# One Trainium2 kernel, four layers: the two bodies of its last feed-forward exchanged, and the end of the attention before it reordered

## The chip, the cores and the metric

The kernel runs on one core of a Trainium2 chip. The metric is the device time of one execution in microseconds (us). Before the change three runs took 574.43, 574.53 and 572.91 us; the median is 574.43. The engines are named as in the profile: PE is TensorE (PEld its weight loads), DVE is VectorE, ACT is ScalarE, POOL is GpSimd, SP is SyncE, which here only issues DMAs.

## What is computed

1024 tokens of width 512 (two batches of 512) pass four layers, each ended by a residual sum and a layer norm without weights:

```python
x = _layernorm(x + _L0_attn_ref(x, ...))    # 8 heads
x = _layernorm(x + _L0_ffn_ref(x, ...))     # silu(x w1') * (x w3'), then w2', 1792 wide
x = _layernorm(x + _L1_attn_ref(x, ...))    # within each token: 32 heads attend to 32 heads
x = _layernorm(x + _L1_ffn_ref(x, ...))     # gate, up, down with ternary weights, 1376 wide
```

In the third layer a token's scores are a 32 by 32 matrix between its own heads; in the fourth,

```python
gate = jnp.einsum('bsh,ih->bsi', x, gate_w) * gate_scale
up = jnp.einsum('bsh,ih->bsi', x, up_w) * up_scale
out = jnp.einsum('bsi,hi->bsh', jax.nn.silu(gate) * up, down_w) * down_scale
```

## The kernel before

The tokens lie in 8 tiles of 128. A product in single precision is made of two or three matmuls on numbers split into a high and a low part (`split_product`, L497 to L503): weights hi with activations hi, weights lo with activations hi, weights hi with activations lo. In the last layer the weights are ternary, so their low parts may all be zero. The kernel finds out while it runs: the weights of that layer are scanned, one number is left in `low_any`, and TensorE loads it into a register (`lo_parts`, L866). Behind the attention, TensorE's program holds the whole last feed-forward twice, `feed_forward1(True)` with the weights' low parts and `feed_forward1(False)` without them, each under a condition of its own:

```python
with pe.If(lo_parts != 0):
    feed_forward1(True)
with pe.If(lo_parts == 0):
    feed_forward1(False)
```

With this data the second body runs. The first holds 836 matmuls, the second 572; the program lies in memory in the order of the source. The other engines have one program for both cases.

All orders are written out by hand, one list of steps per engine, and an engine does its list strictly in order. Semaphores join the lists.

The last feed-forward works on 22 gate/up blocks: chunk j of 128 hidden units (11 of them) for batch b. The order `GU1` is chunks 0 to 3 for batch 0 (blocks 0 to 3), chunks 0 to 3 for batch 1 (blocks 4 to 7), and from there both batches chunk by chunk. A block (`gate_up`, L663) is two halves of 8 matmuls, gate into one PSUM bank and up into another; blocks take turns on banks 0, 1 and 2, 3. A gate half waits for the silu of the block two before (ACT), an up half for the product of the block two before (DVE). Block 4 is the first of batch 1 and waits until tiles 4 to 7 lie transposed in `xh` and `xl` (`pe.wait_ge(dve_xl, ready)`, with ready at 24). The weights come by DMA in units of 256 KB (SP), are split on POOL into a ring of 8 slots, and a slot is free again when the last block that reads it is done. Behind the blocks `down` runs, and each tile ends with residual, moments, normalisation and an output DMA.

What ends the attention for the last tiles, step by step, is a chain over all engines. For a tile s:

- `context1(s)` (L761, PE): probabilities times values, 64 small matmuls into banks 6 and 7.
- `turn_context(s)` (L1381, DVE): transposes the context out of PSUM into `cT` and takes the reciprocal of the sums. It waits for the matmuls and until POOL has read the `cT` of the tile before (`pool_z`).
- `add_context(s)` (L368, POOL): scales, and adds the residual into `z` (two buffers).
- `moments(16 + s)` (L1205, DVE): mean and variance; `shift_context(s)` (L360, POOL): the inverse deviation and the shift.
- `normalise(s)` (L1074, ACT): writes the normalised tile to `x_tok`.
- `transpose_x(2, s, bank)` (L651, PE): four transposes into PSUM; `x_hi` (L963, ACT) and `x_lo` (L1181, DVE) split them into `xh` and `xl`.

The steps of a block on ACT are `silu` and `hidden_hi`, on DVE `hidden_product` and `hidden_lo`; `hidden` is both in turn. For tiles 5, 6 and 7 the chain's steps are interleaved by hand with those of blocks 0 to 3, on PE in `feed_forward1` (L891), on ACT in the list at L1090 to L1108, on DVE in the list at L1411 to L1429. POOL does `add_context(6)`, `add_context(7)`, `shift_context(6)`, `shift_context(7)` in this order, ahead of its ninth unit of the layer's weights.

Of the kernel before, what the change touches and what calls it, by code (L numbers as in the profile page):

```python
# [31 lines left out]
TILES = T // P  # L32
# [45 lines left out]
def build(nc, xT, x, wqkv, bqkv, wo, eye, eye16, units, unit_scale, b1, ffn1_scale, out):  # L78
    with ExitStack() as ctx:
# [217 lines left out]
        def gate_up_banks(layer, k):  # L297
            return (2, 3) if k % 2 else (0, 1)
# [196 lines left out]
        def _(pe):  # L495
# [155 lines left out]
            def transpose_x(layer, t, to):  # L651
                n = layer * TILES + t
                pe.wait_ge(*normalised(n))
                if n < TB:
                    pe.wait_ge(*((act_W, 4), (dve_z, 3), (dve_z, 4), (dve_xl, 1))[n])
                if layer == 2 and t > 0:
                    pe.wait_ge(*((dve_xl, n) if t < 5 else (dve_sub, TILES) if t < 7 else (dve_cT, TILES)))
                for c in range(KC):
                    mm = nc.tensor.transpose(bank[to][:, c * P:(c + 1) * P], x_tok[:, t, c * P:(c + 1) * P], ident[:])  # L659
                mm.then_inc(pe_xT, 1)  # L660


            def gate_up(layer, k, w_lo=True, between=lambda: None):  # L663
                j, b = (GU0, GU1)[layer][k]
                kk = k + layer * len(GU0)
                u = (0, U_GU1)[layer] + 2 * j
                if j == 0:
                    ready = (0, 2 * TILES)[layer] + TB * (b + 1)
                    pe.wait_ge(dve_xl, ready)
                if k == 0 and layer == 0:  # L670
                    pe.wait_ge(act_exp, 4 * 8)
                if k == 0 and layer == 1:
                    pe.wait_ge(dve_ke, TILES)
                    pe.wait_ge(dve_qe, TILES)
                if k == 1 and layer == 1:
                    pe.wait_ge(act_ve, TILES)
                    pe.wait_ge(dve_xl, 2 * TILES + 5)
                g, up = gate_up_banks(layer, k)
                for what, psum, done, free in ((0, bank[g], pe_G, act_silu), (1, bank[up], pe_U, dve_h)):
                    pe.wait_ge(w_ready, u + what + 1)  # L680
                    if k >= 2:
                        pe.wait_ge(free, kk - 1)
                    w = ring[:, ring_index(u + what) % RING].rearrange("p s (c m) -> p s c m", c=KC)
                    cols = slice(b * N, (b + 1) * N)
                    for c in range(KC):
                        mm = split_product(psum, w[:, 0, c, :], w[:, 1, c, :] if w_lo else None, xh[:, c, cols], xl[:, c, cols],
                                           c == 0, c == KC - 1)
                    mm.then_inc(done, 1)
                    if what == 0:
                        between()  # L690
# [70 lines left out]
            def context1(t):  # L761
                pe.wait_ge(dve_prT, t + 1)
                pe.wait_ge(act_vbd, 4 * (t + 1) if t < 7 else 4 * t + 2)
                if t == 7:
                    pe.wait_ge(pool_vbd, 1)
                if t == 0:
                    pe.wait_ge(dve_xl, 2 * TILES)
                    pe.wait_ge(pool_pads, 2)
                if t:
                    pe.wait_ge(dve_cT, t)  # L770
                W = 4 * (E1 + 1)
                for s in range(8):
                    for g in range(4):
                        mm = nc.tensor.matmul(bank[6 + s // 4][32 * g:32 * g + 32, (s % 4) * W:(s % 4 + 1) * W],
                                              prT[:, 4 * s + g, :], vbd[:, 4 * s + g, :, :], start=True, stop=True,
                                              skip_group_check=True)
                mm.then_inc(pe_C1, 1)
# [88 lines left out]
            lo_parts = pe.value_load(low_any[0:1, 0:1])  # L866
# [24 lines left out]
            def feed_forward1(w_lo):  # L891
                gate_up(1, 0, w_lo)
                gate_up(1, 1, w_lo)
                transpose_x(2, 5, 4)
                context1(7)
                gate_up(1, 2, w_lo)
                transpose_x(2, 6, 5)
                gate_up(1, 3, w_lo, lambda: transpose_x(2, 7, 6))
                for k in range(4, len(GU1)):
                    gate_up(1, k, w_lo)  # L900
                down(1, lambda t: None, w_lo)

            with pe.If(lo_parts != 0):
                feed_forward1(True)
            with pe.If(lo_parts == 0):
                feed_forward1(False)


        @block.scalar
        def _(act):  # L910
# [52 lines left out]
            def x_hi(n, bk):  # L963
                act.wait_ge(pe_xT, n + 1)
                t = n % TILES
                nc.scalar.copy(xh[:, :, t * P:(t + 1) * P],  # L966
                               bank[bk].rearrange("p (c n) -> p c n", c=KC)).then_inc(act_xh, 1)

            def silu(layer, k):
                kk = k + layer * len(GU0)  # L970
                act.wait_ge(pe_G, kk + 1)
                if kk >= 2:
                    act.wait_ge(dve_h, kk - 1)
                if layer and k == 0:
                    act.wait_ge(got["fscale"], 16)
                nc.scalar.activation(sg[:, kk % 2, :], bank[gate_up_banks(layer, k)[0]], ACT.Silu,
                                     scale=fscale[:, 0:1] if layer else 1.0).then_inc(act_silu, 1)

            def hidden_hi(layer, k):
                kk = k + layer * len(GU0)  # L980
                j, b = (GU0, GU1)[layer][k]
                act.wait_ge(dve_h, kk + 1)
                nc.scalar.copy(hid(layer, j)[:, 0, b * N:(b + 1) * N], hf[:, kk % 2, :]).then_inc(act_hh, 1)  # L983
# [90 lines left out]
            def normalise(s):  # L1074

                n = 2 * TILES + s
                act.wait_ge(pool_nmr, s + 1)
                nc.scalar.activation(x_tok[:, s, :], z[:, n % 2, :], ACT.Identity, bias=nmr[:, n % 2:n % 2 + 1],
                                     scale=rstd[:, n % 2:n % 2 + 1]).then_inc(act_xn, 1)
# [19 lines left out]
            hidden_hi(1, 0)  # L1099
            normalise(6)  # L1100
            hidden_hi(1, 1)
            x_hi(2 * TILES + 6, 5)
            silu(1, 2)
            normalise(7)
            hidden_hi(1, 2)
            x_hi(2 * TILES + 7, 6)
            for k in range(3, len(GU1)):
# [4 lines left out]
        def _(dve):  # L1112
# [118 lines left out]
            def hidden_product(layer, k):  # L1231

                kk = k + layer * len(GU0)
                dve.wait_ge(act_silu, kk + 1)
                dve.wait_ge(pe_U, kk + 1)
                if kk >= 2:
                    dve.wait_ge(dve_hl, kk - 1)
                h = hf[:, kk % 2, :]
                if layer == 0:
                    tt(h, bank[gate_up_banks(0, k)[1]], sg[:, kk % 2, :], ALU.mult).then_inc(dve_h, 1)  # L1240
                else:
                    if k == 0:
                        dve.wait_ge(got["fscale"], 16)
                    nc.vector.scalar_tensor_tensor(out=h, in0=bank[gate_up_banks(1, k)[1]], scalar=fscale[:, 1:2], in1=sg[:, kk % 2, :],
                                                   op0=ALU.mult, op1=ALU.mult).then_inc(dve_h, 1)
# [129 lines left out]
            def turn_probs(t):  # L1375
                dve.wait_ge(act_E1, t + 1)
                if t:
                    dve.wait_ge(pe_C1, t)
                nc.vector.transpose(prT[:], pr[:]).then_inc(dve_prT, 1)

            def turn_context(t):  # L1381

                dve.wait_ge(pe_C1, t + 1)
                if t:
                    dve.wait_ge(pool_z, t)
                c = banks[3][:, :, 0:16 * (E1 + 1)].rearrange("p b (i e) -> p e b i", e=E1 + 1)
                nc.vector.transpose(cT[:].rearrange("p e (b i) -> p e b i", b=2), c).then_inc(dve_cT, 1)
                dve.wait_ge(dve_cT, t + 1)
                nc.vector.reciprocal(rec1[:], cT[:, E1, :]).then_inc(dve_rec, 1)
# [24 lines left out]
            turn_context(6)  # L1414
            moments(2 * TILES + 5)
            turn_probs(7)
            hidden_product(1, 0)
            turn_context(7)
            x_lo(2 * TILES + 5, 4)
            hidden_product(1, 1)  # L1420
            hidden_lo(1, 0)
            moments(2 * TILES + 6)
            hidden_lo(1, 1)
            moments(2 * TILES + 7)
            x_lo(2 * TILES + 6, 5)
            hidden(1, 2)
            x_lo(2 * TILES + 7, 6)
# [74 lines left out]
```

## Time and profile before

| | |
|---|---|
| median of three runs | 574.43 us |
| the profiled execution | 575.31 us |
| its span, first to last instruction | 573.3 us |
| PE busy | 549.3 us (96%), 3575 matmuls |
| PE weight loads | 437.1 us (76%) |
| POOL busy | 328.4 us (57%) |
| DVE busy | 312.9 us (55%) |
| ACT busy | 200.9 us (35%) |
| mean granted clock of PE | 0.988 of 2.4 GHz |

All times of rows are us from the start of the span. A busy PE says little by itself, since a matmul is counted from its start to its modelled end and one overlaps the next; where it is idle, and until which event, says more. "issue" as the end of an idle time means that no semaphore of another engine explains it. The granted clock is 1.00 at 2.4 GHz and 0.50 at 1.2 GHz.

### The profile page before, as it was taken

To read this page: it belongs to the slowest core of one execution; us is meant where nothing else is said; L and a number is where in the kernel's file an instruction comes from. 1 tells how busy PE (TensorE), PEld (TensorE's weight loads), DVE (VectorE), ACT (ScalarE), POOL (GpSimd) and SP (SyncE) were. 2 spreads that over 40 slices of the span, in tenths; PEclk is the share of its full clock that TensorE was granted. 3 is DMA by queue.
4 is the path that set the end of the run, shared out by engine and by line. 5 is a ranking of instruction groups with operands and counts; after the bars stand their busy time and mean duration, and the time that the engine had idled before them with its cause. 6 is when DMAs were issued, how large, how long until landed. Compare 5 with 4: busy or idle time off the path is not lost.

```text
span 573.3 us, 9060 instructions
## 1 busy us (share of the span) xinstructions
PE 549.3 (96%) x3575; PEld 437.1 (76%) x3576; DVE 312.9 (55%) x462; ACT 200.9 (35%) x342; POOL 328.4 (57%) x324
## 2 busy tenths in 40 slices
PE   9999989999999999999999997999996899999996
PEld 6766656788888888888888885888885678888884
DVE  5776746653554544330015678889996455544075
ACT  1477654232222222220000016668887243333000
POOL 2266401118996676576678684466565259977511
PEclk9999999999999999999999998999997999999998
DMA  8212100014446342112123124222230013322112
GB/s 281 106 55 57 38 1 2 1 35 170 145 152 196 112 127 70 43 45 67 38 77 91 54 93 100 67 57 57 65 86 20 1 37 95 106 74 66 47 55 91
DMA packets 24699, 44.12 MB, mean 77 GB/s; under 512 B 2513, under 2 KB 5842, under 8 KB 24658
## 3 DMA queue, kind: packets, MB, share of 16 engines
q1 hardware_dynamic: 20000, 34.44, 20.8%
q10 hardware_dynamic: 4658, 9.11, 4.8%
q8 instruction: 29, 0.48, 0.4%
q14 instruction: 12, 0.10, 0.1%
HBM read 37.25 MB, written 2.10 MB: 69 GB/s over the span
## 4 chain that ended last, share of the span: by engine, by line
PE 68%; issue 14%; POOL 12%; ACT 4%; DVE 2%; POOLq 0%; DVEq 0%; ACTq 0%
PE banks L498 20%; PE banks L500 19%; PE banks L502 14%; PE banks L609 3%; PE banks L567 2%; PE banks L589 2%; POOL z L375 2%; PE banks L516 2%; POOL ring L487 2%; POOL vs L382 2%; POOL cT L373 2%; POOL rstd L357 2%; POOL ring L483 1%; ACT vbd L1058 1%; PE banks L648 1%
## 5 line engine op out<-in xcount | busy, mean ns | idle before, releaser
L498 PE MATMUL banks<-xh,ring 128*128 128x512 f32 x400 | 159.1, 398 | 3.8 <-issue 3.4
L500 PE MATMUL banks<-xl,ring 128*128 128x512 f32 x400 | 157.2, 393 | 0.0
L487 POOL TENSOR_TENSOR ring<-raw,ring 128x512 fp32r<-128x512 f32 x75 | 100.2, 1336 | 5.9
L498 PEld LDWEIGHTS banks<-xh,ring 128*128 128x128 f32 x400 | 76.2, 190 | 20.5 <-issue 4.0
L500 PEld LDWEIGHTS banks<-xl,ring 128*128 128x128 f32 x400 | 76.1, 190 | 16.2 <-issue 0.5
L502 PE MATMUL banks<-xh,ring 128*128 128x512 f32 x224 | 87.2, 389 | 0.0
L483 POOL TENSOR_TENSOR ring<-raw,uscale 128x512 fp32r<-128x512 f32 x42 | 45.0, 1073 | 64.9 <-PE banks L502 51.7
L498 PE MATMUL banks<-ring,hid 128*128 128x512 f32 x184 | 71.8, 390 | 0.0
L502 PE MATMUL banks<-ring,hid 128*128 128x512 f32 x184 | 71.6, 389 | 0.0
L983 ACT CAST hid<-hf 128x512 fp32r<-128x512 f32 x46 | 28.5, 620 | 111.6 <-DVE hf L1240 74.8
L357 POOL TENSOR_TENSOR rstd<-mv,half 128x1 f32<-128x1 f32 x32 | 19.3, 603 | 80.4 <-DVE mv L1216 79.5
L1252 DVE TENSOR_TENSOR hid<-hf,hid 128x512 fp32r<-128x512 f32 x46 | 41.3, 897 | 33.1 <-ACT hid L983 33.1
L1058 ACT COPY vbd<-vT 32x128 f32<-32x128 f32 x120 | 51.3, 428 | 11.8 <-DVE vT L1364 7.1
L1240 DVE TENSOR_TENSOR hf<-banks,sg 128x512 f32<-128x512 f32 x28 | 19.3, 691 | 60.7 <-PE banks L502 47.3
L1149 DVE TENSOR_REDUCE smax<-banks 128x1 f32<-128x512 f32 x64 | 41.3, 687 | 14.8 <-PE banks L567 14.7
L502 PEld LDWEIGHTS banks<-xh,ring 128*128 128x128 f32 x224 | 42.0, 188 | 8.7
L485 POOL TENSOR_TENSOR raw<-raw,uscale 128x512 f32<-128x512 f32 x42 | 48.6, 1158 | 0.0
L1200 DVE TENSOR_TENSOR z<-banks,x_tok 128x512 f32<-128x512 f32 x16 | 11.0, 690 | 65.0 <-PE banks L502 52.1
L483 POOL TENSOR_TENSOR ring<-raw,ones 128x512 fp32r<-128x512 f32 x33 | 36.0, 1092 | 17.6 <-PE banks L500 13.1
L966 ACT CAST xh<-banks 128x512 fp32r<-128x512 f32 x24 | 13.3, 585 | 88.4 <-PE banks L659 88.4
L502 PEld LDWEIGHTS banks<-ring,hid 128*128 128x128 f32 x184 | 34.5, 188 | 7.2
L498 PEld LDWEIGHTS banks<-ring,hid 128*128 128x128 f32 x184 | 34.5, 188 | 7.1
(138 smaller groups left out, 916.8 us busy)
## 6 DMA issues: line engine op xcount, KB each, us to landing
raw<-units SPq DMA_DIRECT2D x87, 256.0 KB, 2.7
scan<-units ACTq DMA_DIRECT2D x8, 1024.0 KB, 6.2
kbd<-kT SPq DMA_DIRECT2D x32, 128.0 KB, 2.4
x_tok<-x SPq DMA_DIRECT2D x1, 2048.0 KB, 10.7
out<-x_tok SPq DMA_DIRECT2D x8, 256.0 KB, 2.0
xT<-xT SPq DMA_DIRECT2D x4, 256.0 KB, 5.2
xT<-xT SPq DMA_DIRECT2D x2, 512.0 KB, 6.3
bias<-b SPq DMA_DIRECT2D x1, 768.0 KB, 4.0
```

The source lines that it names most:

```text
L357: nc.gpsimd.tensor_tensor(rstd[:, n % 2:n % 2 + 1], mv[:, n % 2, 1:2], half[:], ALU.pow)\
L483: ins = nc.gpsimd.tensor_tensor(hi, w, by, ALU.mult)
L485: ins = nc.gpsimd.tensor_tensor(w, w, by, ALU.mult)
L487: nc.gpsimd.tensor_tensor(lo, w, hi.bitcast(F32), ALU.subtract).then_inc(w_ready, 1)
L498: nc.tensor.matmul(psum, sh, mh, start=first, stop=False)
L500: mm = nc.tensor.matmul(psum, sh, ml, start=False, stop=last and sl is None)
L502: mm = nc.tensor.matmul(psum, sl, mh, start=False, stop=last)
L983: nc.scalar.copy(hid(layer, j)[:, 0, b * N:(b + 1) * N], hf[:, kk % 2, :]).then_inc(act_hh, 1)
L1058: ins = nc.scalar.copy(to[:, :, g, j, 0:E1], vT[32 * g:32 * g + 32].rearrange("p e (s i) -> p s e i", i=4)[:, :, :, j])
L1149: nc.vector.tensor_reduce(smax[:, t, h:h + 1], bank[n % 2], AX.X, ALU.max, negate=True).then_inc(dve_max, 1)
L1240: tt(h, bank[gate_up_banks(0, k)[1]], sg[:, kk % 2, :], ALU.mult).then_inc(dve_h, 1)
L1252: tt(h[:, 1, b * N:(b + 1) * N], hf[:, kk % 2, :], h[:, 0, b * N:(b + 1) * N].bitcast(F32), ALU.subtract).then_inc(dve_hl, 1)
```

## The change

Three lists are reordered; no step is added or left out.

On PE the two bodies change places, so that the one without low parts stands right behind the first compare. Inside the body, the last context product comes ahead of the transposes of tile 5, the transposes of tile 6 go between the two halves of block 3, and those of tile 7 behind block 3. On ACT the normalisation of tile 7 comes ahead of the silu of block 2 and the split of tile 6. On DVE the last context turn comes ahead of the product of block 0, and the moments of tiles 6 and 7 each one step sooner, ahead of the low halves of blocks 0 and 1.

```diff
             def feed_forward1(w_lo):
                 gate_up(1, 0, w_lo)
                 gate_up(1, 1, w_lo)
+                context1(7)
                 transpose_x(2, 5, 4)
-                context1(7)
                 gate_up(1, 2, w_lo)
-                transpose_x(2, 6, 5)
-                gate_up(1, 3, w_lo, lambda: transpose_x(2, 7, 6))
+                gate_up(1, 3, w_lo, lambda: transpose_x(2, 6, 5))
+                transpose_x(2, 7, 6)
                 for k in range(4, len(GU1)):
                     gate_up(1, k, w_lo)
                 down(1, lambda t: None, w_lo)
 
+            with pe.If(lo_parts == 0):
+                feed_forward1(False)
             with pe.If(lo_parts != 0):
                 feed_forward1(True)
-            with pe.If(lo_parts == 0):
-                feed_forward1(False)
@@ ScalarE
             hidden_hi(1, 0)
             normalise(6)
             hidden_hi(1, 1)
+            normalise(7)
+            silu(1, 2)
             x_hi(2 * TILES + 6, 5)
-            silu(1, 2)
-            normalise(7)
             hidden_hi(1, 2)
             x_hi(2 * TILES + 7, 6)
@@ VectorE
             turn_probs(7)
+            turn_context(7)
             hidden_product(1, 0)
-            turn_context(7)
             x_lo(2 * TILES + 5, 4)
             hidden_product(1, 1)
+            moments(2 * TILES + 6)
             hidden_lo(1, 0)
-            moments(2 * TILES + 6)
+            moments(2 * TILES + 7)
             hidden_lo(1, 1)
-            moments(2 * TILES + 7)
             x_lo(2 * TILES + 6, 5)
             hidden(1, 2)
             x_lo(2 * TILES + 7, 6)
```

## Rows read from the trace of the kernel before

**Rows 1.** The waits of TensorE: engine, line, releaser; us in total, times, longest.

```profile
PE banks L659 <- ACT x_tok L1078: 3.9, 2, 2.3
...
PE banks L498 <- issue: 3.4, 1, 3.4
```

**Rows 2.** The instructions of L903 and L905, the two branches: ns min/median/max, start.

```profile
L903 PEldq COMPARE_BRANCH  x1: 3292/3292/3292, 434.3 to 434.3; - x1
...
L905 PEldq COMPARE_BRANCH  x1: 75/75/75, 437.6 to 437.6; - x1
```

**Rows 3.** Timeline of PE, 426 to 464: start us, us, instruction, idle before.

```profile
433.16 1.40 PE L774 MATMUL banks<-vbd,prT 128*32 128x68 f32 x64
437.97 0.77 PE L498 MATMUL banks<-xh,ring 128*128 128x512 f32 x1 [3.41 <-issue]
...
444.00 0.40 PE L498 MATMUL banks<-xh,ring 128*128 128x512 f32 x1
...
448.63 1.15 PE L774 MATMUL banks<-vbd,prT 128*32 128x68 f32 x64
...
455.99 0.66 PE L659 MATMUL banks<-ident,x_tok 128*128 128x128 f32 x4 [2.34 <-ACT x_tok L1078]
...
462.37 0.39 PE L498 MATMUL banks<-xh,ring 128*128 128x512 f32 x1
```

**Rows 4.** Stretches: busy us (x instructions) by engine, granted clock (PEclk), DMA.

```profile
351.00:356.00 5.00, 5.00 (x71) 4.20 (x67) 4.13 (x3) 4.88 (x11) 0.00 (x0) 0.66 0.27 66
437.00:437.50 0.50, 0.00 (x0) 0.00 (x0) 0.50 (x1) 0.30 (x1) 0.42 (x2) 0.56 0.00 0
453.50:456.00 2.50, 0.16 (x2) 0.01 (x1) 0.42 (x4) 0.87 (x2) 1.51 (x3) 1.00 0.00 0
462.30:567.70 105.40, 105.40 (x466) 86.97 (x464) 48.62 (x73) 24.23 (x37) 66.36 (x57) 1.00 0.25 73
```

**Rows 5.** Line 79, the program's end, on TensorE's sequencer: ns, start us.

```profile
L79 PEldq DRAIN  x1: 4267/4267/4267, 563.5 to 563.5; - x1
```

**Rows 6.** Timeline of GpSimd, 426 to 466.

```profile
442.30 1.54 POOL L375 TENSOR_TENSOR z<-cT,x_tok 128x512 f32<-128x512 f32 x1
```

**Rows 7.** Timeline of VectorE, 426 to 466.

```profile
449.85 0.75 DVE L1387 STREAM_TRANSPOSE cT<-banks 128x544 f32<-128x544 f32 x1 [4.37 <-PE banks L774]
...
450.90 0.63 DVE L1184 TENSOR_TENSOR xl<-banks,xh 128x512 fp32r<-128x512 f32 x1
451.45 0.74 DVE L1244 SCALAR_TENSOR_TENSOR hf<-banks,fscale,sg 128x512 f32<-128x512 f32 x1
452.10 0.82 DVE L1252 TENSOR_TENSOR hid<-hf,hid 128x512 fp32r<-128x512 f32 x1
452.84 0.68 DVE L1209 BATCH_NORM_STATS2 stats<-z 128x6 f32<-128x512 f32 x1
...
457.09 0.69 DVE L1209 BATCH_NORM_STATS2 stats<-z 128x6 f32<-128x512 f32 x1
...
458.16 0.68 DVE L1184 TENSOR_TENSOR xl<-banks,xh 128x512 fp32r<-128x512 f32 x1
```

**Rows 8.** Timeline of ScalarE, 426 to 466.

```profile
443.15 0.69 ACT L976 ACTIVATE sg<-banks,fscale 128x512 f32<-128x512 f32 x1
...
449.22 0.69 ACT L976 ACTIVATE sg<-banks,fscale 128x512 f32<-128x512 f32 x1
449.80 0.62 ACT L983 CAST hid<-hf 128x512 fp32r<-128x512 f32 x1
...
459.17 0.81 ACT L1078 ACTIVATE x_tok<-z,nmr,rstd 128x512 f32<-128x512 f32 x1 [1.31 <-POOL nmr L366]
459.89 0.60 ACT L983 CAST hid<-hf 128x512 fp32r<-128x512 f32 x1
460.73 0.59 ACT L966 CAST xh<-banks 128x512 fp32r<-128x512 f32 x1 [0.24 <-PE banks L659]
```

**Rows 9.** Timeline of TensorE, 343 to 353.

```profile
350.78 2.54 PE L755 MATMUL banks<-kbd,qT 128*32 128x128 f32 x57 [3.48 <-issue]
```


## The prediction

> **What bounds the kernel now.** I read the waits of TensorE (PE) first. Two of the three costliest lines there belong to the start of the second feed-forward: one wait of 3.4 us before a matmul of L498, for which the profile names no releaser ("issue"), and two waits for x_tok of ScalarE (ACT, L1078), 3.9 us together [rows 1]. Next the two lines of the branch: the compare of L903, whose jump leaps over the unused body, lasts 3.292 us from 434.3; the compare of L905, which falls into the body behind it, lasts 75 ns at 437.6 [rows 2]. So the nameless wait is the taken jump. The timeline of PE shows the stretch itself [rows 3]: the last but one of the context products ends at 434.56, the first gate matmul starts at 437.97, 14 matmuls stand between 437.97 and 444.00, then PE waits 2.34 us for the transposes at 455.99, and the fifth block (index 4) begins at 462.37. From there to 567.7 PE is busy 105.40 of 105.40 us, 466 matmuls, 0.226 us each, at full granted clock [rows 4]. Whatever brings the fifth block forward brings the end forward by the same amount: the weights on GpSimd (POOL) follow PE there, because a ring slot is freed by a finished block, and the tail behind the last matmul only hangs on it. The granted clock completes the picture: 0.56 at 437.0 to 437.5, at the end of the jump's pause, and still 1.00 in the pause of 453.5 to 456 [rows 4].
>
> **The jump.** In the old order the used body starts behind 3.292 and 0.075 us of compares, in the new one behind 0.075: 3.29 less [rows 2]. The first gate matmul then starts at 437.97 - 3.29 = 434.68, 0.12 behind the context's end. With no pause the clock stays at 2.4 GHz and the 14 matmuls at 0.43 become 0.226: 6.03 - 3.17 = 2.86 us less [rows 3, 4]. The jump over the unused body is now made at PE's end. Its cost there is nothing: PE's sequencer reaches the final drain at 563.5 and waits 4.267 us in it for the matmuls still queued [rows 5]; 3.292 us of jump fit beneath. Without that cover it would stand between the last matmul and the end.
>
> **The moved steps, as a ledger.** No instruction is added, removed or put on a DMA queue; SP's next weight load waits for POOL, and POOL's next unit for the fifth block. POOL's own order is unchanged, only released sooner. What I do is to let the new orders run from 434.68, with the distances from start to start of the old timeline.
> PE: blocks 0 and 1 are 32 matmuls of 0.226 us, 7.25 us, and end at 441.93 [rows 4]. The last context needs probabilities and value blocks whose steps the change does not touch and that are done by then; it runs from 441.93 and ends 1.15 later, 443.1 [rows 3]. The transposes of tile 5 follow to 443.6.
> VectorE (DVE): the moved context turn waits for PE at 443.1, but also until POOL has read the previous context: its addition ends at 442.30 + 1.54 = 443.84 [rows 6]. Nothing in the change makes that earlier, so the chain hangs here from 443.90 on. Context turn and reciprocal 1.05 -> 444.95; product of block 0 0.65 -> 445.60; x_lo of tile 5 0.55 -> 446.15; product of block 1 0.65 -> 446.80; moments of tile 6 1.07 -> 447.87; hidden_lo of block 0 0.74 -> 448.61; then moments of tile 7 [rows 7]. Tile 7's sum on POOL needs a scaling and an addition behind the reciprocal; at twice 1.54 [rows 6] that is 448.1, an estimate, so it delays nothing. From the start of such moments to the normalisation by ACT it is 457.09 to 459.17, 2.08 us [rows 7, 8] -> 450.69. In the old order this was 459.17.
> What is queued behind the moved waits: on ACT normalise(7) now stands ahead of silu(1, 2) and of x_hi of tile 6, so both wait for it; on DVE the product of block 0 stands behind the context turn, and the second half of block 2 on PE needs that product at 445.70, against 445.71 when its first half is through (that half starts at 443.89, when the silu of block 0, 443.15 + 0.69, is done [rows 8]). PE therefore loses some 0.3 us at block 2 and 0.6 at the transposes of tile 6, which fit between the halves of block 3. The transposes of tile 7 end about 452.9.
> Then the fifth block, the first to use the tokens of tiles 4 to 7, needs x_lo of tile 7: normalise 0.72 -> 451.41 silu(1, 2), 0.58 -> 451.99 x_hi of tile 6, 0.59 and a hand-off of 0.03 -> 452.61 x_lo on DVE, 0.55 -> 453.16 product of block 2, 0.79 -> 453.95 hidden_hi, 0.63 -> 454.58 hidden_lo, 0.74 -> 455.32 x_lo of tile 7, 0.69 -> 456.01 [rows 7, 8]. The next thing late is thus a new wait of PE, from 452.9 to 456.0, 3.1 us, ahead of the fifth block.
> The fifth block starts 462.37 - 456.01 = 6.36 us sooner: 3.29 and 2.86 are the jump's and its clock's, but not all of that would come through in the old order: with the old lists the same ledger has the fifth block at about 456.9, behind waits for the transposes of tiles 6 and 7. So I put 5.5 us down to the exchange of the bodies and 0.9 to the three lists.
>
> **The unknown: the clock in the new wait.** The pause of 3.48 us ahead of 350.78 and that of the jump, 3.41, brought the clock down, the one of 2.34 did not [rows 3, 4, 9]. The new one of 3.1 lies between, nearer to those that did. What a fall costs: five us at a mean clock of 0.66 from 351 to 356 are 1.70 us [rows 4]; the other cost 2.86. I take a fall, at the lower price, since the profiled execution, with both, is slower than the usual one: it took 575.31 us (span 573.3), 0.88 above the median of 574.43. Both ends (0 and 2.86) stay in the range. Sum: -6.36 + 1.70 = -4.66, that is 570.65 on the profiled execution and **569.8** against the median.
>
> **Rivals**, all against 574.43.
> The clock holds through the new wait. For it: 2.34 us held, and my 3.1 may be 0.4 too long; against it: 3.4 fell. 574.43 - 6.36 = 568.1.
> The stall is not the jump's and stays where it is, as fetching the body behind a compare that falls through. For it: no row shows a fall-through from this place. Against it: the 75 ns, and the 3.292 that begin with the compare [rows 2]. Its price is the whole first part: blocks 0 and 1 end at 448.1 as now (transposes, then the context at 448.63 follow them [rows 3]), the context at 448.1 + 1.15 = 449.25, its turn starts at 449.32, and the 12.11 us from there to the fifth block give 461.43, 0.94 sooner than now, with a new wait of about 2.9 us in front. If the clock falls there for 2.86, the result is 574.43 - 0.94 + 2.86 = 576.3, slower; it decides from 2.66 us of loss on, below that it is no change (573.5 with the clock held).
> The Trainium skill (Advanced Engine Details and Errata, Control Flow Timing) gives about 108 ns for a compare-and-branch. By that figure neither compare would be worth moving and this rival would hold; the 3.292 us of the taken one disagree with it, the 75 ns of the other come near.
> The wait at the fifth block is longer than the ledger says, because the chain changes engine four times behind normalise(7): with 2 to 4 us more, and a fall, 571.8 to 573.8.
>
> **How the numbers follow.** Fall 0.50 (569.8 to 570.9), hold 0.38 (568.1), stall stays 0.07 (0.03 of it slower), longer wait 0.05 (0.04 of it still faster). A measurement of this kernel can tell about 0.3%, 1.7 us, from no change. Faster: 0.50 + 0.38 + 0.04 = 0.92; same 0.05; slower 0.03. The range takes in hold, less 0.7 for an execution in which the fall at 351 is also smaller (567.4), and the fall at full price, 570.9, plus 1.3 for a chain that much longer (572.2).
>
> **What would show it.** Right: the first compare about 0.1 us and the second one, past the matmuls' issue, above 3; the first gate matmul within 0.5 us of the context's end at full clock; the context turn right behind POOL's addition at 443.9; normalise(7) near 450.7; a wait of PE of about 3 us ahead of the fifth block, released by x_lo of DVE; that block near 456. Wrong: a nameless pause of 3 us that stays ahead of the first gate matmul, a fifth block later than 458, or new pauses of PE behind it.

## The result, and the profile after

| | before | after |
|---|---|---|
| median of 14 executions each, taken in turn | 574.48 us | 569.76 us |
| lowest to highest | 570.40 to 576.71 | 568.55 to 570.42 |
| ratio, with its 95% interval | | 0.9921 [0.9899, 0.9942] |
| the profiled execution | 575.31 us | 568.82 us |
| its span | 573.3 us | 566.8 us |

The change makes the kernel 0.8% faster, 4.7 us between the medians. The executions after lie close together; those before are spread over six microseconds, and the section on the reasons comes back to that.

First the two compares and the end of TensorE's program, all on the sequencer (ns min/median/max, start us), to be read against [rows 2, 5]:

```profile
L903 PEldq COMPARE_BRANCH  x1: 84/84/84, 433.7 to 433.7; - x1
...
L905 PEldq COMPARE_BRANCH  x1: 3322/3322/3322, 557.0 to 557.0; - x1
...
L79 PEldq DRAIN  x1: 882/882/882, 560.4 to 560.4; - x1
```

The first compare falls through in 84 ns where the taken one took 3292. The jump has gone to the end, where it lasts 3.32 us, from 557.0 to 560.3; the drain behind it still has to wait 0.88 us for matmuls that are queued. So the jump ends before TensorE's work does.

The waits of TensorE (us in total, times, longest), against [rows 1]:

```profile
PE banks L498 <- DVE xl L1184: 3.2, 2, 2.8
...
PE banks L659 <- ACT x_tok L1078: 0.5, 1, 0.5
...
PE banks L498 <- ACT sg L976: 0.5, 1, 0.5
```

The wait without a releaser is gone, and of the 3.9 us for x_tok there is 0.5 left. New is a wait of 2.8 us for x_lo of VectorE, and 0.5 us for the silu of block 0. Where they stand, in the timeline of TensorE [rows 3]:

```profile
432.98 1.15 PE L774 MATMUL banks<-vbd,prT 128*32 128x68 f32 x64
434.05 0.50 PE L498 MATMUL banks<-xh,ring 128*128 128x512 f32 x1
...
441.54 1.15 PE L774 MATMUL banks<-vbd,prT 128*32 128x68 f32 x64
...
443.77 0.47 PE L498 MATMUL banks<-xh,ring 128*128 128x512 f32 x1 [0.49 <-ACT sg L976]
...
450.05 0.66 PE L659 MATMUL banks<-ident,x_tok 128*128 128x128 f32 x4 [0.53 <-ACT x_tok L1078]
...
452.40 0.60 PE L659 MATMUL banks<-ident,x_tok 128*128 128x128 f32 x4
455.75 0.50 PE L498 MATMUL banks<-xh,ring 128*128 128x512 f32 x1 [2.76 <-DVE xl L1184]
```

The context of tile 6 ends at 434.13 by its modelled end, and the first gate matmul starts at 434.05, without a pause. The wait of 2.76 us stands ahead of 455.75, the first matmul of the fifth block. Before, that was 462.37. What the block waited for, on VectorE [rows 7]:

```profile
443.74 0.75 DVE L1387 STREAM_TRANSPOSE cT<-banks 128x544 f32<-128x544 f32 x1 [2.77 <-POOL z L375]
...
448.39 0.68 DVE L1209 BATCH_NORM_STATS2 stats<-z 128x6 f32<-128x512 f32 x1
...
452.37 0.69 DVE L1184 TENSOR_TENSOR xl<-banks,xh 128x512 fp32r<-128x512 f32 x1 [1.14 <-ACT xh L966]
...
455.01 0.68 DVE L1184 TENSOR_TENSOR xl<-banks,xh 128x512 fp32r<-128x512 f32 x1
```

on ScalarE [rows 8]:

```profile
450.48 0.82 ACT L1078 ACTIVATE x_tok<-z,nmr,rstd 128x512 f32<-128x512 f32 x1
451.20 0.67 ACT L976 ACTIVATE sg<-banks,fscale 128x512 f32<-128x512 f32 x1
451.77 0.57 ACT L966 CAST xh<-banks 128x512 fp32r<-128x512 f32 x1
...
454.28 0.58 ACT L966 CAST xh<-banks 128x512 fp32r<-128x512 f32 x1
```

and, at the head of the chain, POOL's addition [rows 6]:

```profile
442.11 1.53 POOL L375 TENSOR_TENSOR z<-cT,x_tok 128x512 f32<-128x512 f32 x1
```

The addition ends at 443.64, the context turn starts 0.10 behind it, tile 7's moments at 448.39, its normalisation at 450.48; then come silu of block 2 (451.20), x_hi of tile 6 (451.77), x_lo (452.37), and at the end x_hi of tile 7 (454.28) and x_lo (455.01), which ends at 455.69. From there on TensorE is as full as before [rows 4] (busy us and instructions of PE, PEld, DVE, ACT, POOL, then the granted clock and DMA):

```profile
437.00:437.50 0.50, 0.50 (x4) 0.42 (x3) 0.50 (x1) 0.15 (x1) 0.44 (x2) 1.00 0.00 0
453.00:457.00 4.00, 1.25 (x5) 1.05 (x6) 2.67 (x5) 2.30 (x4) 0.00 (x0) 1.00 0.01 4
455.80:561.20 105.40, 105.40 (x464) 86.96 (x464) 47.89 (x73) 24.25 (x37) 66.59 (x57) 1.00 0.25 73
```

105.40 of 105.40 us at 1.00. The clock is 1.00 where it was 0.56, at 437, and it held through the new wait in this execution.

### The profile page after: what moved, and what is told of

Same layout as the page of the kernel before. It is cut to its first block, busy times and chain, and to the rows that moved or that the text cites. A ratio compares the mean times of both kernels' runs of the same rounds, so it can differ in the third digit from the quotient of the medians.

```text
span 566.8 us, 9060 instructions
## 1 busy us (share of the span) xinstructions
PE 546.3 (96%) x3575; PEld 434.7 (77%) x3576; DVE 311.6 (55%) x462; ACT 200.7 (35%) x342; POOL 328.8 (58%) x324
## 4 chain that ended last, share of the span: by engine, by line
PE 67%; issue 13%; POOL 12%; ACT 4%; DVE 2%; DMA 1%; POOLq 0%; DVEq 0%; ACTq 0%
PE banks L498 20%; PE banks L500 19%; PE banks L502 14%; PE banks L609 3%; PE banks L589 2%; PE banks L567 2%; POOL z L375 2%; PE banks L516 2%; POOL ring L487 2%; POOL vs L382 2%; POOL cT L373 2%; POOL rstd L357 2%; POOL ring L483 1%; ACT vbd L1058 1%; PE banks L648 1%
## 5 line engine op out<-in xcount | busy, mean ns | idle before, releaser
L498 PEld LDWEIGHTS banks<-xh,ring 128*128 128x128 f32 x400 | 75.1, 188 | 20.4 <-DVE xl L1184 3.6
L1252 DVE TENSOR_TENSOR hid<-hf,hid 128x512 fp32r<-128x512 f32 x46 | 40.1, 871 | 31.2 <-ACT hid L983 31.2
```

The lines of the kernel that those rows point to most:

```text
L498: nc.tensor.matmul(psum, sh, mh, start=first, stop=False)
L1252: tt(h[:, 1, b * N:(b + 1) * N], hf[:, kk % 2, :], h[:, 0, b * N:(b + 1) * N].bitcast(F32), ALU.subtract).then_inc(dve_hl, 1)
```

## The experiments

In each trace one distance is compared: from the start of the last product of `context1(6)` to the start of the fifth block. It was 28.04 us before and 21.85 after; what comes ahead of it, the same in all kernels, differs by up to two and a half microseconds from trace to trace (that product starts between 432.77 and 435.31), the distance of one kernel by 0.3.

### Bodies alone, lists alone

```diff
# bodies alone: the kernel before, with
+            with pe.If(lo_parts == 0):
+                feed_forward1(False)
             with pe.If(lo_parts != 0):
                 feed_forward1(True)
-            with pe.If(lo_parts == 0):
-                feed_forward1(False)
# lists alone: the kernel after, with the two conditions put back
```

Bodies alone: 

> The bodies exchanged, all three lists as before. Theory (the taken jump is the main cost, the lists the smaller part): the first compare lasts about 0.1 us, no pause ahead of the first gate matmul, but now the old order shows its own waits: PE waits about 3 us for the transposes of tile 6 and 1.5 to 2 for those of tile 7, and the fifth block starts near 456.9, some 5.5 us sooner than before and about 1 us later than with all of the change; time 569 to 571.5, the upper part if the clock falls in the 3 us wait. Rival (the lists carry the gain, the exchange little): within 1 us of the kernel before, 574.5.

Lists alone: 

> The three lists as in the change, the bodies as before. Theory: the first compare still lasts 3.3 us and the clock falls behind it; the context turn on VectorE starts near 449.3, the fifth block near 461.4, about 0.9 us sooner than before, behind a new wait of PE of 2.5 to 3 us; time 573 to 576, no gain that shows. Rival (the lists carry the gain): near the kernel with the whole change, 569.8.

| | median us (executions) | ratio to before | distance us |
|---|---|---|---|
| bodies alone | 569.44 (7) | 0.9903 [0.9868, 0.9938] | 22.94 |
| lists alone | 574.76 (12) | 0.9992 [0.9960, 1.0023] | 26.34 |

The lists alone change nothing that can be measured. Their first compare is the taken one, and TensorE's two long waits in this stage are the jump's and the new one:

```profile
L903 PEldq COMPARE_BRANCH  x1: 3797/3797/3797, 433.4 to 433.4; - x1
```

```profile
PE banks L498 <- issue: 3.8, 1, 3.8
PE banks L498 <- DVE xl L1184: 2.8, 1, 2.8
```

The distance of 26.34 is 1.70 us shorter than before. Not all of that is the lists': the jump was 0.5 us longer here, and the clock behind it stood at 1.2 GHz from 438.8 to 442.2 only, before from 437.1 to 443.9. Then the clock falls in the new wait and is at 1.2 GHz for the next six microseconds:

```profile
460.00:466.00 6.00, 6.00 (x14) 4.69 (x15) 1.20 (x2) 1.31 (x2) 2.16 (x2) 0.50 0.00 0
```

From the fifth block to the last matmul it takes 107.96 us there, against 104.95 before and 105.08 after.

The bodies alone bring the whole gain. The distance is 22.94, as expected: 1.1 us longer than with all of the change. And yet the median, 569.44, isn't above that of the whole change. The place where the lists' 1.1 us went was open, and the last experiments are about it. In the trace of the bodies alone TensorE waits once for x_tok:

```profile
PE banks L659 <- ACT x_tok L1078: 2.8, 1, 2.8
```

and its timeline shows that this is the wait for the transposes of tile 6, at 450.33:

```profile
450.33 1.11 PE L659 MATMUL banks<-ident,x_tok 128*128 128x128 f32 x4 [2.78 <-ACT x_tok L1078]
...
454.38 0.66 PE L659 MATMUL banks<-ident,x_tok 128*128 128x128 f32 x4
```

The expected second wait, for those of tile 7, isn't there: the clock fell at the end of the first one and made block 3 between the two longer.

```profile
450.40:453.70 3.30, 3.30 (x10) 2.81 (x11) 2.81 (x7) 1.75 (x4) 0.74 (x2) 0.50 0.00 0
```

The normalisation of tile 7 started at 453.51 on ScalarE and ended at 454.33; the transposes followed at 454.38 all the same:

```profile
453.51 0.82 ACT L1078 ACTIVATE x_tok<-z,nmr,rstd 128x512 f32<-128x512 f32 x1 [0.86 <-POOL nmr L366]
```

### How far is the jump?

```diff
# the kernel after, with n = 4, 60, 400
-            with pe.If(lo_parts == 0):
-                feed_forward1(False)
             with pe.If(lo_parts != 0):
-                feed_forward1(True)
+                stay_warm(n)          # n products on zeros
+            with pe.If(lo_parts == 0):
+                feed_forward1(False)
```

> All lists as in the change, the bodies in the old order of conditions, but the first body cut to four small products, so that the first compare is taken over a few instructions only (the body with low parts is left out; with this data it is never run). Theory A (the stall is the fetch of code that lies far away): the taken compare lasts well under 1 us, no pause of PE, time as with the change, 569 to 570. Theory B (any taken jump costs TensorE's sequencer some 3.3 us): the compare lasts 3.3 us as before and the time is 573 to 576.

> As the kernel with the first body cut to four small products, but with sixty of them (some 120 instructions jumped over). Theory A (the stall is the fetch of a page that is not there yet): the taken compare lasts well under 1.5 us, as with four products (0.37 us), unless the jump leads out of what is already fetched, when it lasts near 3.3. Theory B (the cost grows with the number of instructions jumped over): some 0.5 us.

> The same with four hundred small products (some 800 instructions jumped over; the body with low parts, 836 matmuls, is about twice that). Theory A (a fetch of a page): the taken compare lasts 3.2 to 3.8 us, as with the whole body. Theory B (cost grows with the distance): about half of it, 1.5 to 2 us.

The taken compare with 4, 60 and 400 products in the skipped body:

```profile
L903 PEldq COMPARE_BRANCH  x1: 368/368/368, 432.7 to 432.7; - x1
```

```profile
L903 PEldq COMPARE_BRANCH  x1: 359/359/359, 433.6 to 433.6; - x1
```

```profile
L903 PEldq COMPARE_BRANCH  x1: 3292/3292/3292, 433.3 to 433.3; - x1
```

With 4 and 60 products the jump costs 0.37 and 0.36 us and the medians are 569.16 and 569.78, as after the change. With 400 it costs 3.292 us, to the nanosecond what it cost before over 836 matmuls, and the median is 573.52, ratio 1.0003 [0.9976, 1.0030]. Over the 836 matmuls it cost 3.797 in the trace of the lists alone, so the far price is not one number. So neither does every taken jump cost 3.3 us, nor does the cost grow in step with the distance: in these traces it has two levels, near and far, and the edge lies between some 120 and some 800 instructions (a product is a weight load and a matmul). Between the lists alone and the short jump nothing differs but the distance of the jump, and that is worth 5.6 us between their medians.

The Trainium skill (Runtime: NRT & Kernel Launch, Instruction fetch mechanics) has the sequencer fetch its program in blocks of 256 instructions, in sequence, and says that a taken branch to a target outside the blocks at hand waits for a fetch. The two levels agree with that. That the far price is such a fetch isn't shown: in the pause of the kernel before, the instruction queue moved one packet of 0.02 MB between 435.0 and 435.5, but the changed kernel, without a pause, moved such a packet between 435 and 436 too.

The short jump's trace also answers the question of the clock, since it fell right behind the new wait in that execution:

```profile
451.60:454.10 2.50, 0.00 (x0) 0.00 (x0) 1.82 (x4) 1.69 (x3) 0.00 (x0) 1.00 0.00 0
454.80:458.10 3.30, 3.30 (x9) 2.65 (x8) 0.69 (x1) 1.14 (x2) 0.47 (x1) 0.50 0.02 5
```

The wait (451.6 to 454.1) passes at 1.00, the 3.3 us from 454.8 on at 0.50, and from the fifth block to the last matmul it takes 106.69 us, where the changed kernel's trace has 105.08: 1.61 us for a fall there.

The trace with 400 products has the far jump's pause once more, 3.41 us long as before. Before, the clock fell in that pause, at 437.1. Here it held through the pause and behind it, and fell only 1.5 us behind the start of the fifth block (457.67), which again cost 1.61 us:

```profile
433.60:437.00 3.40, 0.00 (x1) 0.03 (x1) 3.01 (x4) 1.62 (x4) 2.28 (x6) 1.00 0.02 5
437.00:443.00 6.00, 6.00 (x27) 4.98 (x28) 3.14 (x8) 5.55 (x8) 4.82 (x7) 1.00 0.01 3
...
459.20:462.60 3.40, 3.40 (x10) 2.62 (x9) 0.45 (x1) 0.69 (x1) 2.25 (x2) 0.50 0.00 0
```

So the length of the pause doesn't decide alone whether the clock falls, and the far jump costs an execution more or less by what the clock does behind it.

### Products in the wait

```diff
# the kernel after, with
                 transpose_x(2, 7, 6)
+                for _ in range(11):
+                    nc.tensor.matmul(bank[7], zeros[:, 0:P], zeros[:], start=True, stop=True)
# bodies alone, with
+                pe.wait_ge(dve_cT, TILES)
+                for _ in range(11):
+                    nc.tensor.matmul(bank[7], zeros[:, 0:P], zeros[:], start=True, stop=True)
                 transpose_x(2, 6, 5)
```

First for the whole change: 

> The change with eleven extra products of 512 columns on zeros (2.4 us at full clock) put into the new wait ahead of the fifth block, into an unused bank. Theory (the slower of the changed kernel's executions, 569.8 against 568.6 to 569.1, are those in which the clock falls in that wait): the wait shrinks to about 0.3 us, the clock holds there, the median is 568.4 to 569.0 and no execution is above 569.4. Rival (the two groups come from elsewhere, for instance from the fall near 350): median 569.8 with the same two groups. If the extra products delay the fifth block themselves, it starts up to 0.3 us later.

The median was 568.30 of 6 executions. One of them, the profiled one, took 570.18 against the expectation; its context had ended 1.4 us late (435.31 against 433.90 for the last product's start), after a fall of the clock as early as 32 us. The wait was 0.4 us, the clock held in it, and the distance was 21.78.

Then four kernels side by side on one chip. The bodies alone with products in their wait: 

> The bodies exchanged with the old lists, and eleven products on zeros in PE's wait for the transposes of tile 6, so that the clock holds there. Theory (with the old lists a fall of the clock in that wait costs next to nothing, because the normalisation of tile 7, two steps later, sets the fifth block anyway): the fifth block still starts 22.9 us behind the end of the context of tile 6, a wait of PE of about 1.7 us appears ahead of the transposes of tile 7, and the time stays within 0.5 us of the kernel with the bodies exchanged alone. Rival (the fall costs there what it costs elsewhere, 1.6 us): the time is 1 to 1.6 us lower in the executions that had the fall, median near 568.3.

The whole change again: 

> The kernel with the whole change once more, beside the others on one chip. Theory: median 569.4 to 569.9, in two groups (568.6 to 569.2 where the clock holds in the wait ahead of the fifth block, 569.7 to 570.4 where it falls); within 0.5 us of the kernel with the bodies exchanged alone. Rival (the lists do bring 0.9 to 1.1 us in the mean, and the first comparison missed it by chance): that much below the kernel with the bodies exchanged alone.

The bodies alone again: 

> The bodies exchanged with the old lists once more. Theory: median 569.2 to 569.7, equal to the whole change. Rival: 570.4 or more, 0.9 or more above the whole change.

The products in the whole change again: 

> The change with the eleven products on zeros ahead of the fifth block once more. Theory (the fall of the clock in that wait is what the lists' saving is lost to): median 568.0 to 568.6, 1 us or more below the whole change and below the bodies exchanged alone. Rival: within 0.5 us of the whole change.

| | median us (executions) | lowest to highest | distance us |
|---|---|---|---|
| whole change | 569.21 (7) | 568.42 to 570.49 | 21.54 |
| bodies alone | 569.44 (6) | 568.42 to 570.46 | 22.74 |
| bodies alone, with products | 569.30 (6) | 568.75 to 570.51 | 22.74 |
| whole change, with products | 568.23 (6) | 567.31 to 570.40 | 21.64 |

With the old lists, holding the clock gains nothing. The distance is 22.74 with and without the products. Two waits for x_tok are left, 0.4 us for tile 6 and 1.5 for tile 7, and the second was not there without them:

```profile
PE banks L659 <- ACT x_tok L1081: 1.9, 2, 1.5
```

With the new lists the products bring the median down by a microsecond. The stretch of the wait and the one behind it, in the last kernel's trace:

```profile
452.40:455.20 2.80, 2.40 (x11) 0.90 (x10) 2.12 (x5) 1.69 (x3) 0.00 (x0) 1.00 0.00 0
455.20:461.00 5.80, 5.75 (x25) 4.79 (x26) 2.39 (x4) 1.93 (x3) 3.40 (x4) 1.00 0.01 4
```

Over both comparisons the whole change has 21 executions, 10 from 568.42 to 569.27 and 11 from 569.76 to 570.49, with none between. The 12 with products have a median of 568.23; nine of them are at 568.59 or below, and only two of the 21. With products in both orders the lists bring 1.07 us (568.23 for 569.30), as much as their distance, 1.1 us, though the ranges of these six executions each overlap. So the 1.1 us by which the lists bring the fifth block forward are there, and the products point to what they are lost to: a fall of the clock in or right behind the wait ahead of the stretch that TensorE fills.

That the upper group is made of the executions with that fall isn't shown. Both traces of the whole change held the clock (568.82 and 568.85). The trace of the same lists that fell there, the short jump's, took only 568.87, as the stretch ahead had ended 1.1 us sooner in it (432.77 against 433.90); and the execution of 570.18 held it, with a stretch ahead that ended late. What the clock does earlier in the execution is a rival for the two groups, and stays open.

### The chain cut shorter

```diff
# the kernel after, ScalarE, behind normalise(7)
-            silu(1, 2)
             x_hi(2 * TILES + 6, 5)
-            hidden_hi(1, 2)
+            silu(1, 2)
             x_hi(2 * TILES + 7, 6)
+            hidden_hi(1, 2)
# VectorE
             x_lo(2 * TILES + 6, 5)
-            hidden(1, 2)
+            hidden_product(1, 2)
             x_lo(2 * TILES + 7, 6)
+            hidden_lo(1, 2)
```

> The change, and behind the normalisation of tile 7 the splits of tiles 6 and 7 no longer wait for the steps of block 2: on ScalarE x_hi of tile 6, silu of block 2, x_hi of tile 7, hidden_hi of block 2; on VectorE x_lo of tile 6, product of block 2, x_lo of tile 7, hidden_lo of block 2. Theory (the new wait of PE hangs on this chain): the fifth block starts 1.4 us sooner relative to the end of the context of tile 6, 20.4 us behind it in place of 21.85, the wait shrinks from 2.8 to about 1.4 us and the clock no longer falls in it; median 567.2 to 568.2. Rival (the wait is set by something else, such as POOL's sums or the weights): the fifth block stays at 21.85 and the time at 569.8.

The distance was 20.00 and the median 566.80 us of 6 executions, 566.14 to 567.42: faster than either kernel, 0.9889 [0.9862, 0.9917] of the one before. The waits of this stage:

```profile
PE banks L498 <- DVE xl L1184: 1.4, 1, 1.4
...
PE banks L659 <- ACT x_tok L1078: 0.5, 1, 0.5
```

The last step puts both tiles' transposes between the halves of block 3 and their splits ahead of all of block 2:

```diff
# TensorE
-                gate_up(1, 3, w_lo, lambda: transpose_x(2, 6, 5))
-                transpose_x(2, 7, 6)
+                gate_up(1, 3, w_lo, lambda: (transpose_x(2, 6, 5), transpose_x(2, 7, 6)))
# ScalarE: normalise(7), x_hi of tile 6, x_hi of tile 7, silu(1, 2), hidden_hi(1, 2)
# VectorE: x_lo of tile 6, x_lo of tile 7, hidden(1, 2)
```

> The change, with the transposes of tiles 6 and 7 both between the halves of block 3, and ahead of all steps of block 2: x_hi of tiles 6 and 7 on ScalarE, x_lo of tiles 6 and 7 on VectorE. Theory: two waits of PE of 0.5 to 0.6 us for the normalisations, none ahead of the fifth block, which starts 19.8 us behind the end of the context of tile 6 (21.85 with the change); no fall of the clock there, median 566.5 to 567.5. Rival (another chain is late next, such as the product of block 2 for the fifth block's second half, or the silu of block 3): the saving is under 1 us and a wait of over 1 us stands in block 4 or 5.

The distance was 19.70 and the median 566.10 us of 6 executions, 565.74 to 566.73, ratio 0.9878 [0.9851, 0.9906]. No wait stands ahead of the fifth block any more:

```profile
PE banks L659 <- ACT x_tok L1077: 1.1, 2, 0.6
PE banks L498 <- ACT sg L975: 0.4, 1, 0.4
```

Both are better than expected: the distances are 20.00 for 20.4 and 19.70 for 19.8, and the medians lie below their expected ranges (567.2 to 568.2 and 566.5 to 567.5). In both traces the clock held in this stage.

## Why the prediction came out as it did

**The jump.** As forecast: 0.084 for 3.292 us, the first gate matmul right behind the context, and full clock there. The rival that the pause isn't the jump's falls with the two-level result. The Trainium skill's 108 ns (Advanced Engine Details and Errata, Control Flow Timing) stand beside 75 and 84 ns of a compare that falls through, 0.36 of one taken to a near target and 3.29 to 3.80 of one taken to a far one: the figure would have missed the whole change.

**The jump at the end.** As forecast, hidden: from the start of the last matmul to the end of the span it is 6.01 us in both traces. The cover was as the rows suggested: of the 4.27 us that the drain waited before, 3.32 went to the jump and 0.88 were left. It is not wide: with the bodies alone the jump took 3.76 and 0.44 were left.

**The ledger.** It had the fifth block 456.01 - 434.34 = 21.67 us behind the last context product, and 21.85 was measured; the normalisation of tile 7 at 450.69 and 450.48, the wait of 3.1 us was 2.76. A list of distances from start to start, run through the new orders by hand, was good to 0.4 us over 12 us and a dozen hand-offs.

**The clock in the new wait.** The forecast took a fall at 1.70 us with a chance of a half. In the profiled execution the clock held, and that execution took 568.82 us against 568.95 by the sum without a fall; this close it is by luck, since the fifth block was 0.18 us further behind the context and the stretch ahead ended 0.44 sooner. Where the clock fell, in the traces of 4 and 400 products, it cost 1.61, and 2.9 in that of the lists alone, where it stayed low for longer. The forecast judged the chance by the length of the pause, 3.1 us being "nearer to those that did". That reading doesn't hold: the 3.41 us of the far jump passed without a fall in the trace with 400 products, and 2.77 us later in the same trace brought one. The executions split about evenly, and the median came to lie in the upper group, next to 569.8; whether that group is the fall is open. In the second comparison, with 4 of 7 executions in the lower group, it was 569.21; half a microsecond of the nearness is luck.

**The step that failed** is the sharing out: "So I put 5.5 us down to the exchange of the bodies and 0.9 to the three lists." In a single execution the fifth block is indeed 1.1 us later with the old lists. But over the executions the exchange alone is as fast: the median is 569.44 against 569.76, and over both comparisons the mean is 569.32 us of 13 executions against 569.45 of 21. The 0.9 us forecast for the lists did not come. The ledger added up positions and charged the clock to the new order alone. The old order has a wait as long, behind which the clock falls as well (in both its traces without products); there a second wait, for tile 7, stands behind and absorbs the fall. The new lists put the one wait directly ahead of a stretch in which every microsecond counts.

**The spread.** Not in the prediction: 66 executions of the kernel before, from 570.06 to 578.57 us, and the changed one from 568.42 to 570.49. The two kernels with the far jump left in are spread like it (lists alone 571.01 to 577.32, 400 products 571.55 to 574.97). Behind the far jump's pause the clock fell in two traces, at different moments, and held in one; that this is all of the spread is argued, not shown.

## What to carry to other kernels

A program that holds two versions of a long stretch should have the one that runs right behind the compare, and the jump where queued work covers it; look for the compare itself in the trace when a wait has no releaser. When an order is changed, ask not only how long each wait becomes but what stands behind it: here a wait ahead of another wait forgave a fall of TensorE's clock, and one ahead of a full stretch didn't. And the steps that hand the last tile over should not queue behind steps whose result is needed later: moving two splits ahead of a silu and a product was worth more than the three reorderings before it.

## What the runs showed of the hardware that was not expected

A taken branch of TensorE's sequencer has two prices in these traces: 0.36 to 0.37 us over 8 or 120 instructions, and 3.29 to 3.80 us over some 800 or more. And the length of a pause doesn't tell whether the clock falls. Of six traces with the new lists and a pause of 2.75 to 2.77 us at the same step of the program, the clock held in three and fell in three, in the pause or up to 1.5 us behind it; behind 3.41 us of the far jump it fell in one trace and held in another.
